# Graph convolution with layer norm: the sixteen output steps interleaved and divided among the engines in another way

**Profile.** How to read it: one execution, slowest core, us unless ns; L and a number is a source line. 1 busy time by engine, 2 the same in 40 slices (tenths; PEclk the granted TensorE clock), 3 DMA queues, 4 the chain that set the end, 5 groups by cost and what they waited for, 6 DMA issues and landing times.

```text
span 995.7 us, 21516 instructions
## 1 busy us (share of the span) xinstructions
PE 922.8 (93%) x8448; PEld 450.5 (45%) x8448; DVE 827.7 (83%) x720; ACT 720.6 (72%) x2607; POOL 235.0 (24%) x442
## 2 busy tenths in 40 slices
PE   0777999999999999999999999999999999999971
PEld 0333444444444444444444444444444444445551
DVE  6999988798788798798798798798798797866687
ACT  5565978877777787787787777877878878741564
POOL 0223033022022022022121121120220230230677
PEclk9988999999999999999999999999999999999995
DMA  9999999989999889999899999999999999999112
GB/s 287 336 362 363 355 303 351 322 311 351 316 316 351 302 327 344 311 327 333 308 346 326 315 340 321 315 337 326 315 335 320 315 345 317 315 220 177 34 57 81
DMA packets 280902, 299.53 MB, mean 301 GB/s; under 512 B 41104, under 2 KB 278672, under 8 KB 280800
## 3 DMA queue, kind: packets, MB, share of 16 engines
q1 hardware_dynamic: 280640, 297.83, 90.7%
q0 software_dynamic: 160, 0.33, 0.1%
HBM read 293.93 MB, written 4.19 MB: 299 GB/s over the span
## 4 chain that ended last, share of the span: by engine, by line
PE 81%; SPq 8%; DVE 4%; DMA 3%; issue 1%; ACT 1%; POOL 1%; DVEq 0%; ACTq 0%; POOLq 0%
PE bank L353 80%; SPq L214 7%; DMA store<-in_adj_dram 3%; SPq L200 2%; DVE store L548 1%; ACT store L456 1%; PE bank L370 1%; DVE agg L521 1%; PE bank L379 1%; DVE shift L539 1%; DVE agg L490 0%; DVE partial L496 0%; ACT store L448 0%; DVE mean_var L528 0%; DVE store L597 0%
## 5 line engine op out<-in xcount | busy, mean ns | idle before, releaser
L353 PE MATMUL bank<-store,xs 32*128 32x512 f32 x8192 | 888.9, 591 | 45.2 <-POOL xs L287 42.3
L419 ACT ACTIVATE junk<-store 128x512 bf16<-128x512 f32 (+1 forms) x1255 | 666.1, 532 | 207.4 <-DVE store L479 125.2
L479 DVE STREAM_TRANSPOSE store<-store 128x1408 f32<-128x1408 f32 (+2 forms) x384 | 597.8, 1584 | 132.6 <-DMA store<-in_adj_dram 127.3
L353 PEld LDWEIGHTS bank<-store,xs 32*128 32x128 f32 x8192 | 418.4, 186 | 508.8 <-issue 453.9
L419 ACT ACTIVATION_READ_ACCUMULATOR junk<-store 128x1 f32 x1255 | 234.3, 187 | 0.0
L490 DVE TENSOR_TENSOR agg<-agg,bank 128x2048 f32<-128x2048 f32 x65 | 146.3, 2250 | 0.1
L251 POOL TENSOR_TENSOR first_sum<-partial 128x11 f32<-128x11 f32 (+2 forms) x24 | 5.1, 211 | 459.3 <-ACT junk L419 459.3
L287 POOL TENSOR_TENSOR xs<-xs,dinv 128x256 f32<-128x256 f32 (+3 forms) x72 | 67.3, 948 | 5.3
L281 POOL TENSOR_TENSOR dinv<-degree,minus_half 128x2 f32<-128x2 f32 (+3 forms) x48 | 59.1, 1232 | 1.9
L261 POOL TENSOR_TENSOR row_sum<-partial 128x11 f32<-128x11 f32 (+2 forms) x24 | 5.0, 208 | 226.9 <-ACT junk L419 214.7
L456 ACT ACTIVATE store<-store,shift,rstd 128x128 f32<-128x128 f32 x64 | 26.4, 482 | 26.4 <-DVE shift L539 26.4
(11 more groups left out here) (31 smaller groups left out, 121.1 us busy)
## 6 DMA issues: line engine op xcount, KB each, us to landing
store<-in_adj_dram SPq DMA_DIRECT2D x352, 704.0 KB, 7.8
xs<-in_x_dram SPq DMA_DIRECT2D x88, 176.0 KB, 3.5
store<-in_adj_dram SPq DMA_DIRECT2D x16, 512.0 KB, 8.8
store<-in_adj_dram SPq DMA_DIRECT2D x16, 384.0 KB, 7.1
store<-in_x_dram SPq DMA_DIRECT2D x16, 256.0 KB, 6.0
out_dram<-store SPq DMA_DIRECT2D x16, 256.0 KB, 2.3
xs<-in_x_dram SPq DMA_DIRECT2D x4, 128.0 KB, 6.9
xs<-in_x_dram SPq DMA_DIRECT2D x4, 96.0 KB, 5.5
```

The source lines that it names most:

```text
L353: mm = nc.tensor.matmul(to[:, q, :], xs[strip, k % 2, g, :], tiles[strip, :, SQ * g:SQ * g + SQ], start=g == 0 and not continues(n), stop= ...
L419: nc.scalar.activation(junk[:, count[0] % 2, 0:size].rearrange("p (t r) -> p t r", r=SQ), chunk_store(n)[:, tiles, SQ * g:SQ * g + SQ], AC ...
L479: nc.vector.transpose(here, here).then_inc(transposed, 1)
```

**Old kernel.**

- time, median of 3 (lowest, highest): 1000.79 us (999.38, 1001.2)
- profiled execution: its time, its span: 997.51 us, 995.7 us
- busy: PE, DVE, ACT, POOL: 93%, 83%, 72%, 24% of the span
- chain that ended last: PE 81%, SyncE's queue 8%, DVE 4%, DMA 3%
- a small GpSimd addition, 128x11 (line 251), mean: 211 ns
- a power on GpSimd, 128x4 (line 325), mean: 1016 ns
- gamma and beta on GpSimd, 128x512 (lines 330, 334), mean: 1268 and 1295 ns

**Computes.**

```python
deg = jnp.sum(adj, axis=0) + 1.0
dinv = deg ** (-0.5)
adj_ = dinv[:, None] * adj * dinv[None, :]
out = adj_ @ (x @ weight) + x @ self_weight + bias
out = jax.nn.relu(out) + x
mu = jnp.mean(out, axis=-1, keepdims=True)
var = jnp.mean((out - mu) ** 2, axis=-1, keepdims=True)
return (out - mu) * jax.lax.rsqrt(var + 1e-5) * ln_gamma + ln_beta
```

**Patch.** Steps 0 to 11 now stand among the last products, 12 to 15 behind them. VectorE writes the join into PSUM and reads it there for ReLU; it now takes the negated mean, and GpSimd multiplies that by the reciprocal deviation (the shift), which VectorE did. GpSimd's gamma and beta follow one step sooner. ScalarE copies step f+1 ahead of normalising step f-1. The third turn of x stands ahead of `collect(0)`, the fourth ahead of `collect(1)`. The squares of each chunk are loaded ahead of the rows of the chunk before. Step 15 is normalised on VectorE, and stored ahead of step 14.

```diff
@@ SyncE: squares of chunk j ahead of rows of chunk j-1; last two stores in the order 15, 14
                 for a in range(QUARTERS):
                     sp.dma_start(x_t[j][...], x_squares[s, a]).then_inc(squares_loaded[j], 16)
-                sp.dma_start(x_row[j], x_view[...]).then_inc(rows_loaded[j], 16)
+                if j >= 1:
+                    rows(j - 1)
+            rows(CHUNKS - 1)
...
@@ GpSimd
+            def shift_of(f):
+                u = f % 4
+                pool.wait_ge(mean_done, f + 1)
+                pool.wait_ge(rstd_done, f + 1)
+                nc.gpsimd.tensor_tensor(shift[u], minus_mean[u], rstd[u], ALU.mult).then_inc(shift_done, 1)
-            for f in range(OUTS):
+            for f in range(OUTS - 1):
                 power(f)
-                if 0 <= f - 2 < OUTS - FAST:
-                    gain(f - 2)
-                    add_beta(f - 2)
+                shift_of(f)
+                if f == OUTS - 2:
+                    power(OUTS - 1)
+                if f >= 1:
+                    gain(f - 1)
+                    add_beta(f - 1)
@@ TensorE
                 if f >= 2:
-                    pe.wait_ge(pre_done, f - 1)
+                    pe.wait_ge(relu_done, f - 1)
...
-            products(n, range(0, 7))
+            products(n, range(0, 4))
             self_and_agg(0)
-            products(n, range(7, every))
+            products(n, range(4, 6))
             self_and_agg(1)
+            products(n, range(6, 8))
+            self_and_agg(2)
+            products(n, range(8, every))
+            self_and_agg(3)
             for j in (2, 3):
-                n, f = SEQ - CHUNKS + j, 4 * j - 6
+                n, f = SEQ - CHUNKS + j, 4 * j - 4
+                self_and_agg(f)
                 pe.wait_ge(collected, j * PIECES)
-                products(n, range(0, 3))
-                self_and_agg(f)
-                products(n, range(3, 6))
+                products(n, range(0, 4))
                 self_and_agg(f + 1)
-                products(n, range(6, 9))
+                products(n, range(4, 6))
                 self_and_agg(f + 2)
-                products(n, range(9, every))
+                products(n, range(6, 8))
                 self_and_agg(f + 3)
-            for f in range(10, OUTS):
+                products(n, range(8, every))
+            for f in range(OUTS - PIECES, OUTS):
                 self_and_agg(f)
@@ ScalarE
+            copy_self(0)
+            set_bias(2)
-            for f in range(OUTS):
-                copy_self(f)
-                if f + 2 < OUTS:
-                    set_bias(f + 2)
-                if f >= 2:
-                    normalise(f - 2)
+            for f in range(OUTS - 1):
+                copy_self(f + 1)
+                if f + 3 < OUTS:
+                    set_bias(f + 3)
+                if f >= 1:
+                    normalise(f - 1)
             normalise(OUTS - 2)
-            normalise(OUTS - 1)
@@ VectorE
+                nc.vector.tensor_scalar(minus_mean[u], mean_var[u][:, :, 0], -1.0, None, ALU.mult).then_inc(mean_done, 1)
...
-                    last = nc.vector.scalar_tensor_tensor(pre[u][:, b, :], aggw_ps[f % 2][:, b * D:b * D + D],
-                                                          dinv_out[:, tile:tile + 1],
-                                                          pre[u][:, b, :],
+                    at = aggw_ps[f % 2][:, b * D:b * D + D]
+                    last = nc.vector.scalar_tensor_tensor(at, at, dinv_out[:, tile:tile + 1], pre[u][:, b, :],
                                                           ALU.mult, ALU.add)
...
-                if f >= 2:
-                    shift_of(f - 2)
...
-                nc.vector.scalar_tensor_tensor(pre[u], pre[u], 0.0, x_row[j][...], ALU.max, ALU.add)
+                v = last_v if f == OUTS - 1 else pre[u]
+                nc.vector.scalar_tensor_tensor(v, tiles4(aggw_ps[f % 2]), 0.0, x_row[j][...], ALU.max, ALU.add)
...
             turn_x(0)
             turn_x(1)
+            turn_x(2)
             dve.wait_ge(const_loaded, 5 * 16)
             dve.wait_ge(dinv_out_ready, QUARTERS)
             collect(0)
-            turn_x(2)
-            output(0)
-            collect(1)
-            output(1)
-            turn_x(3)
-            for f in range(2, 5):
+            for f in range(0, 3):
                 output(f)
+            turn_x(3)
+            collect(1)
+            for f in range(3, 7):
+                output(f)
             collect(2)
-            for f in range(5, 9):
+            for f in range(7, 11):
                 output(f)
             collect(3)
-            for f in range(9, OUTS):
+            for f in range(11, OUTS):
                 output(f)
...
+            for b in range(OUT_TILES):       # step 15 on VectorE alone, in PSUM
+                last = nc.vector.scalar_tensor_tensor(last_v[:, b, :], last_v[:, b, :], mean_var[u][:, b, 0:1], gamma_sb,
+                                                      ALU.subtract, ALU.mult)
+            last.then_inc(last_gained, 1)
+            dve.wait_ge(rstd_done, f + 1)
+            dve.wait_ge(last_gained, 1)
+            for b in range(OUT_TILES):
+                last = nc.vector.scalar_tensor_tensor(res[u][:, b, :], last_v[:, b, :], rstd[u][:, b:b + 1], beta_sb,
+                                                      ALU.mult, ALU.add)
+            last.then_inc(last_finished, 1)
```

More of the change, by code:

```diff
@@ L123, in gcn_kernel @@
         shift = [sb(f"shift{u}", [P, OUT_TILES])[:, :] for u in range(4)]
+        minus_mean = [sb(f"minus_mean{u}", [P, OUT_TILES])[:, :] for u in range(4)]
         def slot(n):
@@ L149, in agg_rows @@
             return agg[:, s, :].rearrange("p (t q r) -> p t q r", q=QUARTERS, r=SQ)
+        last_v = tiles4(bank[1][:, 2 + (OUTS - 1) % 2, :])
+        last_normed = tiles4(bank[0][:, 0, :])
         self_ps = [bank[1][:, u, :] for u in range(2)]
@@ L178, in gcn_kernel @@
         mv_done = sem("mv_done")
+        mean_done = sem("mean_done")
         var_done = sem("var_done")
@@ L218, in _, with rows @@
                     x_block(sp, k, x_loaded[k])
+            def rows(j):
+                s = chunk_of(SEQ - CHUNKS + j)
+                sp.dma_start(x_row[j], x_view[:, s * TILES:(s + 1) * TILES, :]).then_inc(rows_loaded[j], 16)
             for j in range(CHUNKS):
@@ L225, in _ @@
                                  x_squares[s, a]).then_inc(squares_loaded[j], 16)
-                sp.dma_start(x_row[j], x_view[:, s * TILES:(s + 1) * TILES, :]).then_inc(rows_loaded[j], 16)
-            for f in range(OUTS):
+                if j >= 1:
+                    rows(j - 1)
+            rows(CHUNKS - 1)
+            for f in range(OUTS - FAST):
                 u = f % 4
[L230 to L233, removed]
+                sp.wait_ge(finished, f + 1)
+                sp.dma_start(out_view[:, out_tile(f):out_tile(f) + OUT_TILES, :], res[u]).then_inc(stored[u], 16)
+            for i, f in enumerate((OUTS - 1, OUTS - 2)):
+                u = f % 4
+                sp.wait_ge(last_finished, i + 1)
                 sp.dma_start(out_view[:, out_tile(f):out_tile(f) + OUT_TILES, :], res[u]).then_inc(stored[u], 16)
@@ L452, in normalise @@
                 act.wait_ge(shift_done, f + 1)
-                if f >= 4:
+                if f == OUTS - FAST:
+                    act.wait_ge(collected, OUTS)
+                elif f >= 4:
                     act.wait_ge(stored[u], 16 * (f // 4))
+                to = last_normed if f == OUTS - FAST else res[u]
                 for b in range(OUT_TILES):
-                    last = nc.scalar.activation(res[u][:, b, :], pre[u][:, b, :], ACT.Identity,
+                    last = nc.scalar.activation(to[:, b, :], pre[u][:, b, :], ACT.Identity,
                                                 scale=rstd[u][:, b:b + 1], bias=shift[u][:, b:b + 1])
@@ L529, in finish_stats, with var_and_mean @@
                 last.then_inc(mv_done, 1)
-            def var_of(f):
+            def var_and_mean(f):
                 u = f % 4
                 dve.wait_ge(mv_done, f + 1)
+                nc.vector.tensor_scalar(minus_mean[u], mean_var[u][:, :, 0], -1.0, None, ALU.mult).then_inc(mean_done, 1)
                 nc.vector.tensor_scalar(var_eps[u], mean_var[u][:, :, 1], EPS, None, ALU.add).then_inc(var_done, 1)
[L536 to L540, removed]
             def output(f):
@@ L559, in output @@
                 dve.wait_ge(pre_done, f + 1)
-                nc.vector.scalar_tensor_tensor(pre[u], pre[u], 0.0, x_row[j][:, m * OUT_TILES:(m + 1) * OUT_TILES, :],
+                v = last_v if f == OUTS - 1 else pre[u]
+                nc.vector.scalar_tensor_tensor(v, tiles4(aggw_ps[f % 2]), 0.0,
+                                               x_row[j][:, m * OUT_TILES:(m + 1) * OUT_TILES, :],
                                                ALU.max, ALU.add).then_inc(relu_done, 1)
                 if f >= 1:
-                    var_of(f - 1)
```

(26 more changed lines are left out.)

**Outcome.** The kernel now needs 0.66% less time.

The changed kernel took 993.77 us (median of 5; 992.48 to 995.62) against 1000.79 us before (median of 5; 999.38 to 1001.47): ratio 0.9934, 95% interval 0.9921 to 0.9947. Its profiled execution took 994.07 us, with a span of 992.2.

A forecast was written before the change was run, and what follows sets the result against it. TensorE was to set the pace through the last products, GpSimd behind them; 8.8 - 4 + 2 + 2 + 1 - 3.7 - 1 = 5.1 us off 1000.8 gave 996 us, between 992 and 1001.

The forecast's parts named there:

- The ring through the shift: Late steps behind the products: 4.38 us each, ringing VectorE and ScalarE's normalise and copy; copies ahead and shift on GpSimd cut it.
- strongest way to a slower time: Denser steps among the products: busy GpSimd holds up VectorE, delaying collects; with the idle start 1004 us; slower 0.13.
- GpSimd sets the late pace, 3.9 us: Steps behind the products: GpSimd's work, some 3.9 us with waits, sets the pace; remaining four gain 0.5 us each, 2 us.
- Two steps fewer behind the products, 8.8 less 4: Output stage: two steps fewer behind the products gain 8.8 us, but cost TensorE 4 us among them.
- The delayed start, 3.7 us: Before step 0: third turn awaits its squares, first collect ends some 3.5 us later, TensorE idles about 3.7 us.
- Waits for collects, 2 us: Among the products: TensorE's 1.61 us wait for a collect largely goes, once or twice, gaining 2 us.
- The end, 1 us net: Last step: shift and ScalarE's last normalise leave the chain, but step 13's gamma and beta hold the stores; 1 us gained.
- Crowding, 1 us lost: Output stage: a further 1 us lost to step 12 and VectorE's crowding.

**Why the prediction was right, and where its sum was off.**

The prediction said 996 us (992 to 1001), faster; measured were 993.77 us, 7.0 less than before where 5 were forecast. Direction and range held; the sum had terms too small and too large. (Its terms add up to 5.1, and 1000.8 less 5.1 is 995.7; the prediction wrote 995.9.)

**The main cause** is the new division of a step between VectorE and GpSimd. With only the places of the steps put back as before, the kernel took 995.86 us (ratio 0.994), and the output stage, from the last pair of additions of streamed products to the end, took 110.4 us against 116.1 before and 109.0 in the changed kernel: 5.7 of 7.1 us. The new places alone brought 3.7 (112.4 us; the kernel took 997.23 us, ratio 0.996). The order of the two rests on the stages of profiled executions, as the intervals of the ratios overlap. The division takes several things together, added one after another to the kernel before:

| | output stage | from one late join to the next |
|---|---|---|
| before | 116.1 us | 4.38 us |
| shift on GpSimd | 117.0 | 4.43 |
| and ReLU's sum read from PSUM | 113.7 | 3.9 |
| and gamma one step sooner, loads of squares sooner, the new end | 110.4 | 3.9 |
| and the new places and the early third turn (the change) | 109.0 | 3.9 |

**The ring through the shift.** The prediction said that copies ahead and the shift on GpSimd cut the ring of join, shift, normalise, copy and join. The shift did: put back on VectorE in the changed kernel, with ReLU's sum still read from PSUM, the joins came every 4.39 us again, and the kernel took 998.1 us. The copies did not: ScalarE's order of copy, bias and normalise is the same in both kernels until step 15, only written in another way. And the prediction missed that the shift's move alone gains nothing (1001.39 us, ratio 1.0007): a ReLU sum with both inputs in SBUF took 1.22 us when it began in the middle of GpSimd's gamma, and GpSimd's beta behind it 1.59 instead of 1.27; beside an idle GpSimd the same sum took 0.66. With the sum read from PSUM it took 0.66 us at the same place in gamma. In the changed kernel with the sum put back in SBUF the joins came every 4.43 us (997.23 us), so both halves are needed. The prediction did name engines holding each other up as its strongest way to a slower time; in the changed kernel this is left in the negated mean, 1.03 us instead of 0.16. It costs no time there, since GpSimd sets the pace of those steps anyway; with GpSimd's addition of beta left out, joins came every 2.8 to 2.9 us.

The Trainium skill's page "SBUF — State Buffer", section "Who interferes with whom", says that a VectorE instruction with two SBUF inputs contends with a GpSimd instruction that reads SBUF, and one with at most one such input, outside the two-port modes, does not; the later one waits. The traces agree in both halves: 1.22 us with two inputs from SBUF, 0.66 with one of them from PSUM, and the gamma that had begun first kept its 1.27 us. The negated mean, with one SBUF input, stood still as well; whether it ran in a two-port mode no trace here shows.

**GpSimd sets the late pace, 3.9 us.** Right (3.88 and 3.89). The prediction made it worth 0.5 us for each of the four steps behind the products, 2 us, and that was too little. Only two of the four intervals came at GpSimd's pace; the first two were 2.82 and 2.94 us, VectorE's own, for GpSimd had caught up during the last collect (it stood idle 3.28 us there) and could not yet hold anyone back. The four took 13.5 us, and 16.8 in the kernel with the places alone changed: 3.3, not 2.

**Two steps fewer behind the products, 8.8 less 4.** With the places alone changed, the stretch behind the last collect was 8.75 us shorter and that collect came 4.9 later, somewhat below the 4.8 net that was predicted: 3.9 us up to step 15's join, 3.7 in the stage. On top of the new division the places add 2.9 (110.4 to 107.5 us, with the third turn left behind the first collect), since a late step is then cheaper, 3.9 us instead of 4.4. The early turn that came with them takes 1.5 of it back.

**The delayed start, 3.7 us.** The mechanism was right and this was the term most mis-sized: TensorE waited 1.52 us for its first bias. The third turn's squares landed 20.9 us into the stage, not 24.6 as before; the prediction allowed for 1.5 us sooner and it was 3.7, of which 2.7 lie in their issue, 6.16 us instead of 8.90. Why that was shorter stays open. The turn put back behind the collect removed the wait, and the stage was 107.5 us; in the times (993.68 us) this is not resolved. In three other kernels that kept the early turn the wait was 1.52, 2.26 and 2.48 us.

**Waits for collects, 2 us.** They fell from 2.23 to 1.45 us: 0.8, and to 1.51 by the places alone, so that the 4.9 above holds most of this. **The end, 1 us net:** 15.2 to 13.9 us, 1.3. The prediction had the last stores held by step 13's gamma and beta, and so it was: step 15 was ready 1.8 us before its store, which had to follow step 13's. That ScalarE's last normalise would leave the chain was misread, for the chain before had no row of ScalarE behind step 15's join. **Crowding, 1 us lost:** no run showed it by itself.

In sum: from the last collect to step 15's join 27.9 us became 15.9 (12.0 gained, where 8.8 + 2 was predicted), the last collect came 6.2 later (predicted 4 - 2 + 3.7 + 1 = 6.7), the end is 1.3 shorter (predicted 1); 12.0 - 6.2 + 1.3 = 7.1. That the 6.7 came so near is luck in part: a start held 2.2 us too costly stood against collect waits that gave back 1.2 less than was thought and two more steps that put the last collect off by more (4.9 us in the kernel with the places alone changed, though its waits were shorter). What of the 3.3 us between the table's third and fourth kernels is gamma sooner, and what the new end, was not taken apart; all of it lies behind step 15's join, which came 96.5 us into the stage in both, so the earlier loads gave nothing up to there.

**What to carry to other kernels.**

When a small operation is moved to GpSimd to open a ring, look at what VectorE does while GpSimd is busy: here an operation with two SBUF inputs paid for it, and one input in PSUM avoided that. Small operations paid too, the shift and the negated mean, so look at where they stand. Find the engine that sets the late pace after the change and count how many steps it can really hold back: an engine that had time to catch up does not bind the first ones. And compare the order of instructions, not the source: a rewritten loop may issue the same sequence.

**What the hardware showed that was not expected.**

ReLU's sum (scalar_tensor_tensor, 128x512 f32) took 0.66 us with one input in PSUM and 1.20 to 1.22 us with both in SBUF, both times begun about 0.6 us into a GpSimd multiplication of 1.27 us. With both in SBUF and GpSimd idle it took 0.66. The loss was on both sides: GpSimd's next addition took 1.59 instead of 1.27.

The granted clock fell behind some of TensorE's waits at the start of the output stage. With GpSimd's beta left out, and nothing changed ahead of it, the first collect began 0.95 us later than in the changed kernel and TensorE waited 2.48 us for its first bias, yet step 0's join came 2.6 us later. The window behind that wait in this run's trace (length; busy us and count of PE, PEld, DVE, ACT, POOL; then the granted clock, the DMA share and GB/s):

```profile
911.50:914.00 2.50, 2.37 (x11) 2.40 (x12) 0.00 (x0) 0.82 (x2) 0.00 (x0) 0.53 1.23 186
```

The granted clock was 0.53 of full speed, near the lower level (1.2 of 2.4 GHz), and the first eight products of step 0 took 2.01 us; in the changed kernel, after a wait of 1.52 us, they took 1.13 at a granted clock of 1.00. With ReLU's sum back in SBUF a wait of 2.26 us was followed by a granted clock of 0.65 and 1.60 us for these products. The length of one wait doesn't decide it alone: in the kernel before, late steps behind waits of 2.00 and 2.26 us kept 1.00, and the clock was 0.60 in the step behind the third, of 2.34.
